# Two small attentions ahead of a transformer block: loads reordered, folds cut to the keys, sums moved

### Which function is being tuned?

```python
# x: (32, 32, 256), cond: (32, 256); all float32
# 1: modulated RMS norm, attention with 16 heads of 16, o + o @ W_out
xn = rms_norm(x, g_norm) * (1 + scale) + shift          # scale, shift = split(cond @ W_emb + b_emb)
q, k, v = heads(xn @ W_qkv)                             # q and k are RMS-normed for each head
o = softmax(q k^T / 4) v
c = o + o @ W_out
# 2: causal attention with 16 heads of 16
q, k, v = heads(c @ w_qkv.T + b_qkv)
x = x + softmax(causal(q k^T / 4)) v @ w_out.T + b_out
# 3: adaLN block: 16 heads of 128, then a GELU feed-forward of 1024
shift1, scale1, gate1, shift2, scale2, gate2 = split(cond @ ada_w + ada_b, 6)
y = x + gate1 * (attention(ln(x) * (1 + scale1) + shift1) + out_b)
y = y + gate2 * (gelu((ln(y) * (1 + scale2) + shift2) @ ffn_w1 + ffn_b1) @ ffn_w2 + ffn_b2)
# 4: quantised feed-forward: weights rounded to -1, 0, 1 by the mean of their sizes
x = x + bitlinear(relu(gate)^2 * up, w_down)            # gate, up = split(bitlinear(rms_norm(y), w_gate_up))
```

### What was edited?

The loads come in a new order and in smaller parts: the second attention's weights ahead of the rest, the weights of the first head group ahead of those of the quantised feed-forward (`wgu`, `wdn`), half of `w_out` and all of the feed-forward behind the last group. `rows` is laid out for all partitions in HBM instead of broadcast by the load; the identity, the causal mask and the repeated condition are made on GpSimd instead of loaded. Only the keys of the second attention are folded; for queries and values o2T = (o + o W)^T is formed on TensorE, with W_out in the order of the small heads. x and b_out are added by TensorE into the accumulator of the second output product, and the layer norm reads it there. The sums of weight sizes, their spread over the partitions and the rounding of the weights follow later, inside the second stage and behind it.

```diff
         loads = [
-            ("in_pack1", [(pack1[:, :], a["pack1"])]),
-            ("in_w_scale", [(cond_rep[:, :, :], a["cond_rep"]), (w_emb[:, :, 0:D], a["w_emb"][:, :, 0:D])]),
-            ("in_w_shift", [(w_emb[:, :, D:2 * D], a["w_emb"][:, :, D:2 * D])]),
-            ("in_w_qkv1", [(w_qkv1[:, :, :], a["w_qkv1"])]),
-            ("in_pack2", [(pack2[:, :], a["pack2"])]),
-            ("in_w_qkv2", [(w_qkv2[:, :, :], a["w_qkv2"])]),
-            ("in_ada", [(ada_w[:, :, :], a["ada_w"])]),
-            ("in_rows", [(rows[:, :], a["rows"].broadcast_to([P, NR]))]),
-            ("in_w_ffn", [(wgu[:, :, :], a["w_gate_up"]), (wdn[:, :, :], a["w_down"])]),
-            ("in_w_out2", [(w_out2[:, :, :], a["w_out2"])]),
-            ("in_pack3", [(pack3[:, :], a["pack3"])]),
-            ("in_w_qkv_g0", [(w_qkv[0][:, :, :, :], a["w_qkv"][0])]),
-            ("in_w_qkv_g1", [(w_qkv[1][:, :, :, :], a["w_qkv"][1])]),
-            ("in_w_out", [(w_out[:, :, :], a["w_out"])]),
-            ("in_w_qkv_g2", [(w_qkv[2][:, :, :, :], a["w_qkv"][2])]),
-            ("in_w_qkv_g3", [(w_qkv[3][:, :, :, :], a["w_qkv"][3])]),
-            ("in_w_ff", [(w_ff1[:, :, :], a["w_ff1"]), (w_ff2[:, :, :], a["w_ff2"])]),
+            ("in_pack1", pack1[:, :], a["pack1"]),
+            ("in_w_scale", w_emb[:, 0, :, :], a["w_emb"][0]),
+            ("in_w_shift", w_emb[:, 1, :, :], a["w_emb"][1]),
+            ("in_w_qkv1_k0", w_qkv1[:, 0, :], a["w_qkv1"][0]),
+            ("in_w_qkv1_k1", w_qkv1[:, 1, :], a["w_qkv1"][1]),
+            ("in_w_qkv2", w_qkv2[:, :, :], a["w_qkv2"]),
+            ("in_w1_fold", w1_fold[:, :, :], a["w1_fold"]),
+            ("in_w1_apply", w1_apply[:, :, :], a["w1_apply"]),
+            ("in_ada0", ada_w[:, 0, :, :], a["ada_w"][0]),
+            ("in_rows", rows[:, :], a["rows"]),
+            ("in_w_out2", w_out2[:, :, :], a["w_out2"]),
+            ("in_pack3", pack3[:, :], a["pack3"]),
+            ("in_ada1", ada_w[:, 1, :, :], a["ada_w"][1]),
+            ("in_ada2", ada_w[:, 2, :, :], a["ada_w"][2]),
+            ("in_w_qkv_g0", w_qkv[0][:, :, :, :], a["w_qkv"][0]),
+            ("in_wgu", wgu[:, :, :], a["w_gate_up"]),
+            ("in_wdn", wdn[:, :, :], a["w_down"]),
+            ("in_w_qkv_g1", w_qkv[1][:, :, :, :], a["w_qkv"][1]),
+            ("in_w_out0", w_out[:, 0:H // 2, :], a["w_out"][0]),
+            ("in_w_qkv_g2", w_qkv[2][:, :, :, :], a["w_qkv"][2]),
+            ("in_w_qkv_g3", w_qkv[3][:, :, :, :], a["w_qkv"][3]),
+            ("in_w_out1", w_out[:, H // 2:H, :], a["w_out"][1]),
+            ("in_w_ff1", w_ff1[:, :, :], a["w_ff1"]),
+            ("in_w_ff2", w_ff2[:, :, :], a["w_ff2"]),
         ]
...
         def _(pool):
...
+            G.affine_select(ident[:, :], ones[:, :], pattern=[[-1, P]], compare_op=ALU.is_equal, fill=0.0,
+                            base=0, channel_multiplier=1).then_inc(sem("ident_made"), 1)
+            loaded(pool, "in_pack1")
+            G.tensor_copy(cond_rep[:, :, :].rearrange("p k (b t) -> p (k b) t", t=T),
+                          cond.rearrange("p k b -> p (k b)").unsqueeze(2).broadcast_to([P, KD * B, T])).then_inc(sem("cond_spread"), 1)
...
-            loaded(pool, "in_pack2")
-            G.tensor_tensor(w1out, w1out, identp, ALU.add).then_inc(sem("w1out_made"), 1)
...
+            for w1, name, made in ((w1_fold, "in_w1_fold", "w1_fold_made"), (w1_apply, "in_w1_apply", "w1_apply_made")):
+                loaded(pool, name)
+                for k in range(KD):
+                    own = w1[:, k, k * P:(k + 1) * P]
+                    G.tensor_tensor(own, own, ident[:, :], ALU.add).then_inc(sem(made), 1)
             loaded(pool, "in_rows")
-            loaded(pool, "in_pack3")
-            G.tensor_tensor(x, x, b_out, ALU.add).then_inc(sem("x_biased"), 1)
...
         def _(pe):
...
-                last = mm(qk_ps, xn[:, k, :], w_qkv1[:, k, 0:2 * D], start=(k == 0), stop=(k == KD - 1))
+                last = mm(k_ps, xn[:, k, :], w_qkv1[:, k, K_COLS], start=(k == 0), stop=(k == KD - 1))
             last.then_inc(sem("qk_made"), 1)
+            accumulate(q_ps, [(xn[:, k, :], w_qkv1[:, k, Q_COLS]) for k in range(KD)]).then_inc(sem("qk_made"), 1)
...
-            def fold(j):
-                rr, cols, dst = FOLD[j]
-                accumulate(dst, [(w1out[:, k, rr * P:(rr + 1) * P], w_qkv2[:, k, cols]) for k in range(KD)]
+            def fold(rr):
+                accumulate(bank(FOLD_BANKS[rr], cols=D), [(w1_fold[:, k, rr * P:(rr + 1) * P], w_qkv2[:, k, K_COLS]) for k in range(KD)]
                            ).then_inc(sem("fold_made"), 1)
...
-            loaded(pe, "in_pack2")
-            keep_warm(2, 7)
-            loaded(pe, "in_w_qkv2")
-            pe.wait_ge(sem("w1out_made"), 1)
-            fold(0)
+            keep_warm(3, 7)
+            pe.wait_ge(sem("ident_made"), 1)
             for n, c in enumerate((1, 0)):
...
             scores(1)
-            fold(2)
-            pe.wait_ge(sem("fold_kept"), 2)
-            fold(3)
-            pe.wait_ge(sem("masks_made"), 2)
+            loaded(pe, "in_w_qkv2")
+            pe.wait_ge(sem("w1_fold_made"), KD)
+            for rr in range(KD):
+                fold(rr)
+            pe.wait_ge(sem("masks_made"), 1 + B)
...
             pe.wait_ge(sem("oT_kept1"), 1)
+            for m in range(KD):
+                last = accumulate(o2T_ps[:, m, :], [(w1_apply[:, r, m * P:(m + 1) * P], oT[:, r, :]) for r in range(KD)])
+            last.then_inc(sem("o2T_made"), 1)
             for m in range(KD):
                 last = accumulate(k2T_ps[:, m, :],
                                   [(w_fold[:, r, (KD + m) * P:(KD + m + 1) * P], oT[:, r, :]) for r in range(KD)])
             last.then_inc(sem("k2T_made"), 1)
-            pe.wait_ge(sem("fold_kept"), 6)
+            pe.wait_ge(sem("o2T_kept"), 1)
             for m in range(KD):
-                accumulate(q2T_ps[m], [(w_fold[:, r, m * P:(m + 1) * P], oT[:, r, :]) for r in range(KD)]
+                accumulate(q2T_ps[m], [(w_qkv2[:, k, m * P:(m + 1) * P], o2T[:, k, :]) for k in range(KD)]
                            ).then_inc(sem("q2T_made"), 1)
-            accumulate(v_ps[1], [(oT[:, r, :], w_fold[:, r, 2 * D:3 * D]) for r in range(KD)]).then_inc(sem("v_made2"), 1)
             pe.wait_ge(sem("qT_kept2"), 1)
             pe.wait_ge(sem("kT_kept2"), 2)
             scores(2)
+            accumulate(v_ps[1], [(o2T[:, k, :], w_qkv2[:, k, V_COLS]) for k in range(KD)]).then_inc(sem("v_made2"), 1)
...
+            for k in range(KD):
+                mm(y2_ps[:, k * P:(k + 1) * P], xT[:, k, :], ident[:, :], start=(k == 0), stop=False)
+            mm(y2_ps, ones[0:1, :], b_out[0:1, :], start=False, stop=False)
             loaded(pe, "in_w_out2")
             pe.wait_ge(sem("oT_kept2"), 1)
-            accumulate(y2_ps, [(oT[:, r, :], w_out2[:, r, :]) for r in range(KD)]).then_inc(sem("y2_made"), 1)
+            for r in range(KD):
+                last = mm(y2_ps, oT[:, r, :], w_out2[:, r, :], start=False, stop=(r == KD - 1))
+            last.then_inc(sem("x1_made"), 1)
...
-            pe.wait_ge(sem("wsum_made"), 3)
-            mm(wsum_ps[:, 0:1], ones[:, :], wsum[:, 0:1], start=True, stop=False)
-            mm(wsum_ps[:, 0:1], ones[:, :], wsum[:, 1:2], start=False, stop=True)
-            mm(wsum_ps[:, 1:2], ones[:, :], wsum[:, 2:3], start=True, stop=True).then_inc(sem("wsum_spread"), 1)
+            def sizes_spread():
+                pe.wait_ge(sem("wsum_made"), 3)
+                pe.wait_ge(sem("vh_kept"), 2)
+                mm(wsum_ps, ones[:, :], wsum[:, :], start=True, stop=True).then_inc(sem("wsum_spread"), 1)
...
             for g in range(1, NG):
+                if g == 2:
+                    sizes_spread()
                 project_qk(g)
...
         def _(act):
...
             for g in range(NG):
                 keep_k(g)
+                if g == 0:
+                    loaded(act, "in_wgu")
+                    for k in range(KD):
+                        weight_size(k, wgu[:, k, :])
                 if g < NG - 1:
                     keep_v(g)
                     head_exp(g)
+                    if g == 0:
+                        loaded(act, "in_wdn")
+                        weight_size(KD, wdn[:, :, :])
...
         def _(dve):
...
-            dve.wait_ge(sem("y2_made"), 1)
-            dve.wait_ge(sem("x_biased"), 1)
-            V.tensor_tensor(x1[:, :], y2_ps, x, ALU.add).then_inc(sem("x1_made"), 1)
...
-            layer_norm(1, x1[:, :], "x1_made", scale1, shift1)
+            layer_norm(1, y2_ps, "x1_made", scale1, shift1)
...
-            units()
             keep_q(0)
             soft_heads(0)
             for g in range(1, NG):
-                if g < NG - 1:
-                    quantise(g - 1, 0)
+                if g == 2:
+                    units()
+                    quantise(0, 0)
                 keep_q(g)
                 keep_a(g - 1)
-                if g < NG - 1:
```

(179 more changed lines are left out.)

144 lines of the change are left out of this document (69 added, 75 removed).

### What does the profiler show before the change?

How to read it: one execution, slowest core, us unless ns; L and a number is a source line. 1 busy time by engine, 2 the same in 40 slices (tenths; PEclk the granted TensorE clock), 3 DMA queues, 4 the chain that set the end, 5 groups by cost and what they waited for, 6 DMA issues and landing times.

```text
span 100.3 us, 1971 instructions; the slowest of 8 cores (97.1 to 100.3 us)
## 1 busy us (share of the span) xinstructions
PE 88.7 (88%) x797; PEld 63.3 (63%) x797; DVE 52.8 (53%) x143; ACT 33.3 (33%) x82; POOL 10.2 (10%) x29
## 2 busy tenths in 40 slices
PE   6819978999989996999998999999999699998960
PEld 2329537879655644967956995996773499635330
DVE  0322244661359357324997739707737760396971
ACT  5300063833551594133402132141201588035000
POOL 7700060000000060800000000000002000000000
PEclk9995899999999999999999999999999999999998
DMA  2699999999899999999999999400000000000001
GB/s 68 118 283 294 295 363 317 238 180 241 244 356 363 326 309 369 325 374 332 314 358 358 310 338 369 193 0 0 0 0 0 0 7 0 0 0 0 0 0 52
DMA packets 3288, 19.29 MB, mean 192 GB/s; under 512 B 336, under 2 KB 1360, under 8 KB 2000
## 3 DMA queue, kind: packets, MB, share of 16 engines
q1 hardware_dynamic: 3280, 19.17, 60.5%
HBM read 19.04 MB, written 0.13 MB: 191 GB/s over the span
## 4 chain that ended last, share of the span: by engine, by line
DMA 44%; PE 30%; DVE 11%; SPq 10%; issue 3%; ACT 1%; DVEq 0%
DMA w_qkv_g<-in_w_qkv 44%; PE ps L283 16%; SPq L236 10%; PE ps L490 6%; PE ps L534 3%; PE ps L478 2%; PE ps L558 1%; DVE w_emb L915 1%; PE ps L468 1%; DVE w_qkv L986 1%; DVE ada_w L989 1%; DVE hmax L976 1%; DVE w_qkv L967 1%; DVE w_qkv L972 1%; DVE w_qkv L969 1%
## 5 line engine op out<-in xcount | busy, mean ns | idle before, releaser
L289 PE MATMUL ps<-warm 128*128 128x512 bf16 x57 | 15.5, 411 | 1.0 <-POOL warm L245 1.0
L283 PE MATMUL ps<-xmT,w_qkv_g 128*128 128x128 f32 x128 | 15.2, 277 | 0.7 <-DMA w_qkv_g<-in_w_qkv 0.7
L283 PEld LDWEIGHTS ps<-xmT,w_qkv_g 128*128 128x128 f32 x128 | 14.7, 192 | 1.7 <-DMA w_qkv_g<-in_w_qkv 0.9
L289 PEld LDWEIGHTS ps<-warm 128*128 128x128 bf16 x57 | 5.9, 105 | 7.2 <-issue 1.6
L490 PE MATMUL ps<-w_out,aT 128*128 128x256 f32 x32 | 7.8, 388 | 0.2 <-DVE aT L866 0.2
L646 ACT ACTIVATE kh<-ps,pack 128x128 f32<-128x128 f32 x16 | 4.6, 368 | 9.7 <-PE ps L283 9.7
L283 PE MATMUL ps<-w_qkv_g,xmT 128*128 128x512 f32 x16 | 7.6, 599 | 0.0
L283 PE MATMUL ps<-w_qkv,pack 128*128 128x256 f32 x24 | 6.4, 396 | 1.0 <-DMA w_qkv<-in_w_qkv 1.0
L490 PEld LDWEIGHTS ps<-w_out,aT 128*128 128x128 f32 x32 | 5.8, 190 | 1.5 <-issue 0.8
L828 DVE TENSOR_TENSOR qh<-ps,pack 128x512 f32<-128x512 f32 x4 | 2.8, 690 | 7.6 <-issue 4.6
L283 PE MATMUL ps<-ada_w,cond_rep 128*128 128x512 f32 (+1 forms) x16 | 6.1, 505 | 0.0
(11 more groups left out here) (161 smaller groups left out, 132.5 us busy)
## 6 DMA issues: line engine op xcount, KB each, us to landing
w_qkv_g<-in_w_qkv SPq DMA_DIRECT2D x4, 1536.0 KB, 39.8
w_out<-in_w_out SPq DMA_DIRECT2D x1, 2048.0 KB, 41.2
w_ff<-in_w_ff SPq DMA_DIRECT2D x2, 1024.0 KB, 37.0
w_qkv<-in_w_qkv SPq DMA_DIRECT2D x2, 768.0 KB, 9.3
ada_w<-in_ada_w SPq DMA_DIRECT2D x1, 1536.0 KB, 15.9
wgu<-in_w_gate_up SPq DMA_DIRECT2D x1, 1408.0 KB, 25.5
rows<-in_rows SPq DMA_DIRECT2D x1, 1280.0 KB, 21.0
wdn<-in_w_down SPq DMA_DIRECT2D x1, 768.0 KB, 27.2
```

What stands on the lines that cost most here:

```text
L283: last = mm(dst, w, m, start=(k == 0), stop=(k == len(pairs) - 1))
L289: mm(ps[:, b, :], warm[:, :], warm[:, :].unsqueeze(1).broadcast_to([P, 4, P]), start=True, stop=True)
```

### How long did it take before?

| | |
|---|---|
| time, median of 3 runs | 103.59 us (102.5 to 104.72) |
| the profiled execution: its time, its span | 102.33 us, 100.3 us |
| spans of the 8 cores | 97.1 to 100.3 us |
| TensorE (PE) busy | 88.7 us, 88% of the span, x797 |
| VectorE, ScalarE, GpSimd busy | 52.8, 33.3, 10.2 us |
| DMA | 3288 packets, 19.29 MB, mean 192 GB/s |
| chain that ended last | DMA 44%, PE 30%, DVE 11%, SPq 10% |

### What did the forecast say?

The prediction took TensorE's chain through the two small attentions and the order of the loads to set the start of the heads. With the loads just keeping up, 103.6 - 4.2 = 99.4 us, range 97.3 to 101.5.

### Faster or slower?

Change in run time: -5.1%.

The kernel after takes 98.06 us (median of 4, 97.86 to 98.13) against 103.69 us (median of 4, 102.5 to 104.72): ratio 0.949, 95% interval 0.9409 to 0.9572. It is faster by 5%, and the spread of its runs is smaller too. All ratios and intervals here leave out slow executions (over 1.5% above the fastest of their kernel, or with one die behind the other at a lower clock), the medians do not, so the two can differ a little.

A forecast was written before the change was run, and what follows sets the result against it.

The forecast's parts named there:

- the chain's 4.3 us: TensorE's work through the two small attentions before the heads: all gains less o2T's cost, 4.3 us; heads begin near 35.8 us.
- The wait for x: Adding x with its bias on TensorE removes a 2.1 us wait for GpSimd and VectorE's sum: 2.5 us gained.
- the load, the fold, the wait for weights and the keys: Early TensorE chain: 1.0 us from the first conditioning product's load; 1.5 us from second weights, moved fold and keys first.
- the new product o2T: Eight 128x128 matmuls added on TensorE ahead of the second scores, costing 1.0 us.
- the folds: Four folds go from TensorE, most having filled time in which it waited anyway: 0.3 us gained.
- The loads keep up: Second group's weights land near 41.6 us, wanted at 41.7; third's near 49.4, wanted near 50.5: loads just keep up.
- the 1.8 us forecast: Loading rows plainly takes some 1.8 us less than the broadcast; if rows stay slow, about that much gain is lost.
- The way to slower: ScalarE's sums, ahead of values and exponentials, hold TensorE some 4 us, and o2T costs more: 104.5 us; slower 0.05.

### Why the total was right and its parts were not

The main cause of the 5.1% is the load side of the change: `rows` as a plain load, the new order of the large loads, and the sums of weight sizes, their spread and the rounding moved behind the start of the heads. Alone, on the old chain of TensorE, it made the kernel faster by 3.6% (0.9644, interval 0.951 to 0.9778); the new chain, with its own first loads but the large loads and the sums as before, gave 1.5% (0.9851, 0.9757 to 0.9944). By the medians alone the two are 3.2% and 2.0%, and their intervals just overlap, so which is larger is clearer than by how much. Of the load side the largest part shown is one line: with `rows` copied from a full-size array instead of broadcast by the load, and nothing else changed, the kernel before already gained 2.2% (0.9779, 0.9628 to 0.9931). The rest of the load side was not tried in parts.

- **The time.** 99.4 us was forecast, range 97.3 to 101.5; 98.06 was measured. The heads were to begin near 35.8 us and began at 36.13 on the slowest core, 35.7 to 36.3 on all. The total and the direction held; the division into causes failed, in the steps below. That the chain's 4.3 us (4.2 in the sum that gave the time) came so near to the 4.02 us by which the heads moved on the slowest core (40.15 to 36.13) was luck: the load side alone had brought them to 37.81, and the chain gave the other 1.68.
- **The wait for x was charged to the wrong cause.** The prediction gave 2.5 us to moving x and its bias onto TensorE, since VectorE had waited 2.1 us for GpSimd there. Most of that wait cost nothing: TensorE's product for the same sum ran until some 0.3 us before VectorE began. And GpSimd itself waited for a load that stood in the queue behind the broadcast. With the plain load alone, VectorE waited for TensorE instead and began its sum at 34.98 us rather than 36.14 on the slowest core, and no work had moved. With x on TensorE but the old loads, TensorE of the slowest core waited 1.00 us for `w_out2` and 1.85 us for the layer norm behind ScalarE's late sums; in the kernel after it waited 0 and 0.24 us there. Moving an operation that waits for a late load does not remove the lateness.
- **One core was read for all eight.** The sum used the slowest core of before. It was one of four late cores, 99.6 to 100.3 us long; their partners took 97.1 to 98.3, with the heads at 37.7 to 38.3 us. A chain shorter by 4.3 us should have brought every core to the same degree. Against those partners the heads began only 1.5 to 2.3 us earlier, against the late cores 3.3 to 4.4.
- **The chain gained less, and in other places.** Set against the old chain with the load side mended, up to the first scores 3.05 us were gained, where the load, the fold, the wait for weights and the keys had been put at 2.5. The old chain still waited 2.28 us for `w_emb` and 1.07 us for the second weights there, so earlier first loads are a part of this gain, and how large a part was not tried alone. From there to the second scores, the new product o2T, put at a loss of 1.0 us with 0.3 back for the folds, lost 0.36, partly because the values' product left that place. That product now runs behind the second scores, so ScalarE spreads the values in between the exponentials, and TensorE waited 1.27 us for it. So the last stretch before the heads lost 1.01 us where 2.5 us of gain were forecast: from the second scores to the attention's product with the values it took 4.21 us against 3.08, from there to the heads 7.55 against 7.67. The stretch that holds the products for x gained 0.12 us. Net: 1.68 us, not 4.3.
- **The loads keep up.** This held. The second group was forecast to find its weights landed at 41.6 us, 0.1 us before they were wanted; on seven cores the trace shows no wait for them, on the eighth 0.19 us. The broadcast in place of the plain load, on the new order, gave back 1.43 to 2.21 us of waiting at that group on one core of each pair, around the 1.8 us forecast; yet the time rose only to 98.52 us (0.9539 against 0.949, intervals overlap).
- **The way to slower did not come.** The prediction's strongest way to a slower kernel was some 4 us of TensorE waiting for ScalarE's sums. They stand beside the second stage without holding TensorE: from the first to the third group it took 14.6 us, against 15.1 before with 0.48 us of waiting in it, and 14.5 on the two cores of before that did not wait.

### What carries over to other kernels?

Look at the spans of all cores before pricing a change: if one core of each pair is late, find what is late there, and price the change on both kinds of core. When the engine that is named as releaser had itself waited for a load, follow the wait to the queue, and fix the load rather than the operation; and look at what else the waiting engine needed, since only the wait that ends last costs time. A small block that every partition needs can be cheaper as a full-size array than as a broadcast, though it reads more distinct bytes (here 1280 KB in place of 10 KB).

### What did the runs show of the hardware that was not expected?

- A broadcast load slowed one core of a pair only. Reading one 10 KB row for 128 partitions, the late core's slices fell to 135 to 244 GB/s while its DMA engines were 99% busy (20 to 28 us on core 5), and the partner's stayed near 300 to 390. Which core of a pair was late changed between executions: the spans of one execution of the kernel before were 100.8 and 97.0, 97.4 and 100.6, 98.8 and 100.3, 100.5 and 96.9 us. With distinct addresses, and nothing else changed, no core fell like that, and both cores of a pair read mostly at 300 to 360 GB/s. That the two cores of a pair share one HBM stack, with about 358 GB/s for each when both stream, is what the Trainium skill states (HBM Reference, "Specifications (TRN2)"); the plain loads here agree with that figure. What makes the broadcast unfair no run here shows.
- A short idle stretch can cost TensorE its clock, and need not. With the old loads on the new chain, TensorE waited 1.85 us for the layer norm on cores 0 and 3 alike. On core 0 the next 32 matmuls took 3.81 us; on core 3 they took 5.47, with a mean granted clock of 0.66 in the 5 us from 38 us on, so part of them ran at 1.2 GHz and part at 2.4:

```profile
37.03 0.44 PE L450 MATMUL ps<-ident,xmod 128*128 128x128 f32 x2 [1.85 <-DVE xmod L837]
37.31 0.59 PE L309 MATMUL ps<-warm 128*128 128x512 bf16 x2
37.95 5.47 PE L303 MATMUL ps<-xmT,w_qkv_g 128*128 128x128 f32 x32
```

  With the broadcast in the new order, cores 0 and 6 waited 2.21 and 1.92 us for the second group's weights, and its 32 matmuls took 5.47 us; cores 3 and 4 waited 1.43 and 1.56 us, and there they took 3.84. In the kernel before, cores 1, 5 and 7 waited 2.93, 2.37 and 2.47 us for the first weights (`w_emb`) and all three lost the clock (core 5: 0.66 from 7 to 12 us). With the load side alone on the old chain, core 4 waited 2.04 us for them and lost it, and core 1 waited 2.09 us and kept it. In the kernel after, no wait of TensorE in the first 70 us reached 1.3 us, and no core's mean clock was below 0.990 in any of its four executions. What the kept clock is worth in time was not tried alone.
